# Eps of every layer norm as two constant groups in its statistics, with a new static order

### What is the reference?

```
xn = layernorm(x)                                  # (x - mean) / sqrt(var + 1e-5)
s = tanh(concat(xn, causal_attention(xn)) @ w_out.T + b_out)
y = xn
for l in range(2):
    q, k, v = heads(shift_token(y) @ wqkv[l])      # 8 heads of 64
    q, k = rotary(l2norm(q) * qs), rotary(l2norm(k) * ks)
    y = y + local_attention(q, k, v) @ wo[l]       # windows of 64, with the window before
    h = shift_token(y)
    h = (h - mean(h)) / sqrt(var(h) + 1e-5) * ln_g + ln_b
    a, g = split(h @ w1[l] + b1[l])
    y = y + (a * gelu(g)) @ w2[l] + b2[l]
out = x + s * silu(y)
```

### What does the change do?

The statistics of each layer norm get room for two more groups behind the pair that bn_stats writes. Each has no elements, a mean of 0 and a sum of squares of D * EPS / 2. bn_aggr reads all four groups, and what it gives as variance has eps in it. POOL's addition of eps, its tile and its semaphore go away. The places of nearly all steps in ORDER change too; the diff shows only the lists below.

```diff
 ORDER = {
-        "keep_busy": [..., 82, 83, 85, 87, 88, 123, 124, 125],
-        "k_project": [34, 66, 107, 159, 266, 330, 387, 447],
-        "keep_busy_late": [588, 589, 592, 595],
-        "exp_table": [423],
-        "round_weights": [171, 243, 253],
-        "dec_exps": [104, 173],
-        "exps_even": [141, 191, 220, 305, 366, 432, 470, 513],
-        "exps_odd": [146, 198, 227, 311, 370, 437, 475, 519],
-        "tanh": [468, 507],
-        "gelu": [235, 241, 246, 285, 294, 298, 347, 349, 358, 402, 405, 413, 494, 497, 509, 541, 544, 552, 555, 561,
-        567, 584, 587, 591],
-        "silu_tanh": [535, 573, 580, 597],
-        "inverse_std": [16, 22, 80, 91, 209, 263, 314, 375, 446, 517, 533, 568],
-        "split_weights": [201, 247, 268],
-        "k_inverse": [56, 144, 180, 230, 279, 356, 400, 463],
-        "q_inverse": [96, 127, 161, 211, 288, 346, 421, 452],
+        "keep_busy": [..., 66, 67, 72, 86, 97, 98, 109, 116],
+        "k_project": [36, 68, 112, 163, 261, 332, 384, 451],
+        "keep_busy_late": [531, 572, 574, 595],
+        "exp_table": [9],
+        "round_weights": [140, 175, 184],
+        "dec_exps": [110, 180],
+        "exps_even": [148, 196, 252, 312, 366, 428, 471, 513],
+        "exps_odd": [158, 204, 259, 321, 380, 441, 474, 518],
+        "tanh": [142, 225],
+        "gelu": [234, 235, 243, 289, 290, 298, 351, 352, 361, 412, 413, 422, 483, 496, 498, 534, 541, 551, 562, 569,
+        571, 584, 586, 588],
+        "silu_tanh": [536, 575, 590, 597],
+        "inverse_std": [18, 26, 87, 93, 215, 263, 323, 383, 442, 512, 544, 563],
+        "split_weights": [236, 249, 275],
+        "k_inverse": [106, 150, 193, 255, 308, 374, 401, 480],
+        "q_inverse": [71, 125, 173, 224, 284, 341, 414, 465],
...
-        stats = sb("stats", [P, NT + TILES, 6])
+        stats = sb("stats", [P, NT + TILES, 12])
         mean_var = sb("mean_var", [P, NT + TILES, 2])
-        var_eps = sb("var_eps", [P, NT + TILES])
...
             def inverse_std(i):
 
                 pool.wait_ge(aggregated, i + 1)
-                pool.tensor_scalar(var_eps[:, i:i + 1], mean_var[:, i, 1:2], EPS, None, ALU.add).then_inc(var_made, 1)
-                pool.wait_ge(var_made, i + 1)
-                pool.tensor_tensor(rstd[:, i:i + 1], var_eps[:, i:i + 1], minus_half[:, 0:1],
+                pool.tensor_tensor(rstd[:, i:i + 1], mean_var[:, i, 1:2], minus_half[:, 0:1],
                                    ALU.pow).then_inc(rstd_made, 1)
...
             dve.memset(act_set[:], 0.0)
+            extra = stats[:, :, 6:12].rearrange("p i (g k) -> p i g k", k=3)
+            dve.memset(extra[:, :, :, 0:2], 0.0)
+            dve.memset(extra[:, :, :, 2:3], D * EPS / 2)
...
-                dve.bn_stats(stats[:, u, :], x_in[:, u, :]).then_inc(in_measured, 1)
+                dve.bn_stats(stats[:, u, 0:6], x_in[:, u, :]).then_inc(in_measured, 1)
...
-                dve.bn_stats(stats[:, NT + n, :], ffn_banks(n)[0][:, 0:D]).then_inc(ffn_measured, 1)
+                dve.bn_stats(stats[:, NT + n, 0:6], ffn_banks(n)[0][:, 0:D]).then_inc(ffn_measured, 1)
```

More of the change, by code:

```diff
@@ L50 @@
 ORDER = {
-        "keep_busy": [1, 2, 3, 4, 5, 6, 7, 8, 9, 11, 12, 14, 17, 19, 20, 21, 24, 25, 27, 30, 31, 32, 33, 36, 37, 39,
-        40, 41, 42, 43, 44, 46, 47, 48, 50, 51, 58, 59, 64, 65, 73, 74, 82, 83, 85, 87, 88, 123, 124, 125],
-        "x_transpose": [26, 49, 95, 105, 258, 315, 374, 427],
-        "k_project": [34, 66, 107, 159, 266, 330, 387, 447],
[L55 to L73, removed]
-        "keep_busy_late": [588, 589, 592, 595],
-        "exp_table": [423],
-        "round_weights": [171, 243, 253],
@@ L77 @@
[L77 to L83, removed]
-        "win_masks": [94],
-        "dec_exps": [104, 173],
-        "dpT_copy": [113, 185],
-        "q_copy": [116, 154, 195, 257, 329, 384, 444, 483],
-        "k_copy": [129, 166, 208, 267, 336, 396, 457, 491],
@@ L89 @@
-        "exps_even": [141, 191, 220, 305, 366, 432, 470, 513],
-        "exps_odd": [146, 198, 227, 311, 370, 437, 475, 519],
-        "p_copy_even": [160, 204, 251, 324, 389, 448, 485, 525],
-        "p_copy_odd": [163, 210, 264, 333, 393, 455, 487, 532],
-        "tanh": [468, 507],
-        "o_copy": [187, 237, 291, 355, 426, 480, 505, 550],
-        "norm_copy": [217, 276, 327, 388, 467, 529, 546, 578],
-        "gelu": [235, 241, 246, 285, 294, 298, 347, 349, 358, 402, 405, 413, 494, 497, 509, 541, 544, 552, 555, 561,
@@ L97 @@
-        567, 584, 587, 591],
-        "silu_tanh": [535, 573, 580, 597],
[L99 to L122, removed]
-        "inverse_std": [16, 22, 80, 91, 209, 263, 314, 375, 446, 517, 533, 568],
-        "split_weights": [201, 247, 268],
-        "k_sum": [63, 135, 190, 240, 318, 368, 407, 477],
-        "k_inverse": [56, 144, 180, 230, 279, 356, 400, 463],
@@ L135 @@
-        "in_aggregate": [13, 18, 75, 81],
-        "ffn_aggregate": [206, 261, 312, 373, 443, 516, 530, 564],
+        "keep_busy": [1, 2, 3, 4, 5, 6, 7, 8, 10, 11, 13, 14, 17, 19, 20, 21, 23, 25, 27, 29, 32, 33, 34, 35, 38, 39,
+        41, 42, 43, 45, 49, 50, 52, 53, 54, 56, 58, 60, 62, 63, 64, 65, 66, 67, 72, 86, 97, 98, 109, 116],
+        "x_transpose": [28, 44, 101, 111, 253, 313, 372, 432],
+        "k_project": [36, 68, 112, 163, 261, 332, 384, 451],
+        "q_project": [46, 89, 124, 154, 264, 324, 388, 443],
@@ new lines @@
+        "dec_tokens": [73, 149],
+        "dec_query": [76, 135],
+        "v_project": [81, 104, 143, 216, 309, 367, 439, 482],
+        "dec_scores": [102, 171],
+        "dec_transpose": [119, 187],
+        "q_transpose": [117, 151, 190, 250, 315, 377, 447, 481],
+        "dec_context": [131, 194],
+        "k_transpose": [130, 169, 208, 273, 330, 396, 454, 492],
+        "scores": [137, 179, 233, 287, 348, 408, 462, 497],
+        "p_transpose_even": [159, 201, 257, 319, 381, 438, 476, 519],
@@ new lines @@
+        "p_transpose_odd": [166, 213, 269, 336, 393, 449, 484, 522],
+        "apply_values": [176, 222, 285, 345, 405, 466, 506, 529],
+        "output": [198, 242, 305, 362, 423, 494, 524, 549],
+        "shift": [206, 254, 314, 373, 429, 504, 533, 556],
+        "norm_transpose": [220, 271, 328, 391, 456, 520, 553, 570],
+        "up": [226, 229, 240, 278, 281, 294, 338, 343, 357, 399, 403, 419, 470, 472, 490, 527, 537, 547, 558, 564,
+        567, 581, 582, 585],
+        "down": [247, 300, 364, 425, 510, 561, 576, 592],
@@ new lines @@
+        "keep_busy_late": [531, 572, 574, 595],
+        "exp_table": [9],
+        "round_weights": [140, 175, 184],
+        "token_shift": [31, 47, 103, 128, 256, 316, 376, 436],
+        "k_square": [40, 74, 118, 177, 283, 344, 390, 460],
+        "dxw_copy": [79, 155],
+        "q_square": [51, 100, 136, 164, 270, 331, 404, 448],
+        "dq_copy": [83, 145],
+        "dec_masks": [59],
+        "v_copy": [90, 114, 152, 221, 329, 375, 446, 500],
+        "win_masks": [94],
+        "dec_exps": [110, 180],
@@ new lines @@
+        "dpT_copy": [127, 189],
+        "q_copy": [122, 156, 200, 268, 327, 385, 450, 489],
+        "k_copy": [132, 174, 214, 279, 335, 402, 458, 495],
+        "exps_even": [148, 196, 252, 312, 366, 428, 471, 513],
+        "exps_odd": [158, 204, 259, 321, 380, 441, 474, 518],
+        "p_copy_even": [167, 210, 265, 337, 392, 453, 485, 525],
+        "p_copy_odd": [170, 217, 277, 342, 397, 455, 493, 526],
+        "tanh": [142, 225],
+        "o_copy": [192, 238, 302, 358, 420, 491, 521, 545],
@@ new lines @@
+        "norm_copy": [223, 274, 333, 395, 463, 523, 555, 577],
+        "gelu": [234, 235, 243, 289, 290, 298, 351, 352, 361, 412, 413, 422, 483, 496, 498, 534, 541, 551, 562, 569,
+        571, 584, 586, 588],
+        "silu_tanh": [536, 575, 590, 597],
+        "in_stats": [12, 16, 77, 82],
+        "in_norm": [22, 30, 95, 105],
+        "hT_rest": [262, 322, 382, 440],
+        "tables": [37, 55, 123, 126],
+        "k_rope": [48, 96, 133, 185, 286, 360, 400, 464],
+        "k_sums": [75, 85, 129, 205, 304, 346, 394, 473],
@@ new lines @@
+        "k_clip": [84, 91, 160, 230, 306, 370, 398, 477],
+        "q_sums": [61, 108, 141, 168, 276, 334, 406, 457],
+        "dec_bias": [92, 157],
+        "q_clip": [69, 121, 161, 211, 280, 339, 410, 461],
+        "q_rope": [70, 113, 147, 172, 282, 340, 421, 452],
+        "dec_max": [107, 178],
+        "dec_inverse": [120, 195],
+        "dec_add": [138, 199],
+        "max_even": [144, 191, 241, 299, 356, 418, 467, 505],
+        "max_odd": [153, 197, 245, 307, 371, 437, 469, 508],
+        "x_add": [203, 248, 311, 369, 427, 499, 528, 554],
@@ new lines @@
+        "ffn_stats": [209, 258, 318, 378, 431, 507, 540, 559],
+        "ffn_norm": [219, 267, 326, 387, 445, 517, 550, 566],
+        "hidden": [237, 239, 246, 292, 296, 301, 353, 359, 363, 415, 417, 424, 487, 501, 503, 543, 548, 552, 565,
+        573, 578, 587, 589, 593],
+        "ffn_add": [251, 310, 368, 430, 515, 568, 583, 596],
+        "half_answer": [538, 579, 591, 598],
```

(16 more changed lines are left out.)

### What did one profiled run look like?

The page is one execution under the profiler, slowest core; times in us unless marked ns, Lnnn a source line. Parts: engine busy times, 40 slices in busy tenths (PEclk is TensorE's granted clock), DMA queues, the critical chain, the costliest instruction groups (busy, mean ns, idle before and its releaser), DMA issues.

```text
span 117.0 us, 3182 instructions; the slowest of 8 cores (116.6 to 117.0 us)
## 1 busy us (share of the span) xinstructions
PE 107.7 (92%) x1122; PEld 85.8 (73%) x1122; DVE 79.7 (68%) x221; ACT 87.5 (75%) x217; POOL 78.5 (67%) x87
## 2 busy tenths in 40 slices
PE   5999999999997999999899999989699999989780
PEld 4665756767896878789788888769488977878650
DVE  1439896992966855599739955895992184555762
ACT  4044699499796799929997999899849979982440
POOL 0507999999999998789848993995999102501200
PEclk9999999999999999999999999999999999999998
DMA  3799995310000001200000004000000021000010
GB/s 70 170 282 305 306 284 177 109 34 0 8 0 0 6 0 42 49 6 3 0 0 6 0 3 91 8 0 0 0 6 0 0 59 38 0 22 6 3 45 22
DMA packets 3887, 6.32 MB, mean 54 GB/s; under 512 B 558, under 2 KB 1966, under 8 KB 3872
## 3 DMA queue, kind: packets, MB, share of 16 engines
q1 hardware_dynamic: 3872, 6.12, 18.9%
HBM read 4.79 MB, written 0.26 MB: 43 GB/s over the span
## 4 chain that ended last, share of the span: by engine, by line
PE 42%; POOL 29%; ACT 10%; DVE 9%; issue 7%; DVEq 0%; ACTq 0%; POOLq 0%
PE psum L1136 6%; POOL k_rnorm L455 6%; POOL q_rnorm L461 6%; PE psum L915 4%; POOL qa L467 4%; POOL ka L486 4%; POOL ka L480 3%; PE psum L1067 3%; ACT prob L584 3%; PE psum L950 3%; POOL qa L473 3%; PE psum L1084 3%; PE psum L1046 2%; PE psum L1075 2%; POOL wqkv_lo L449 2%
## 5 line engine op out<-in xcount | busy, mean ns | idle before, releaser
L584 ACT ACTIVATE prob<-psum,nmax 128x128 f32<-128x128 f32 x64 | 17.5, 387 | 1.7 <-DVE nmax L787 1.5
L455 POOL TENSOR_TENSOR k_rnorm<-k_ssq_c,minus_half 128x8 f32<-128x8 f32 x8 | 13.1, 1643 | 6.7 <-DVE k_ssq_c L748 6.7
L1136 PE MATMUL psum<-hnT,w_sb 128*114 128x128 f32 (+1 forms) x96 | 13.8, 280 | 0.7 <-ACT hnT L608 0.7
L461 POOL TENSOR_TENSOR q_rnorm<-q_ssq_c,minus_half 128x8 f32<-128x8 f32 x8 | 13.2, 1645 | 0.1
L1136 PEld LDWEIGHTS psum<-hnT,w_sb 128*114 128x114 f32 (+1 forms) x96 | 11.5, 178 | 2.0 <-ACT hnT L608 1.2
L945 PE MATMUL psum<-wqkv_sb,hT 128*128 128x512 f32 x24 | 12.4, 609 | 0.0
L440 POOL TENSOR_SCALAR var_eps<-mean_var 128x1 f32<-128x1 f32 x12 | 2.7, 222 | 14.4 <-DVE mean_var L699 14.4
L620 ACT ACTIVATE gl<-psum,b_sb 114x128 f32<-114x128 f32 (+1 forms) x24 | 8.5, 367 | 4.5 <-PE psum L1136 4.2
L467 POOL TENSOR_TENSOR qa<-qa,qb 128x512 f32<-128x512 f32 x8 | 10.2, 1270 | 1.9 <-DVE qb L771 1.9
L787 DVE TENSOR_REDUCE nmax<-psum 128x4 f32<-128x512 f32 x16 | 10.4, 681 | 1.0 <-PE psum L1037 1.0
L836 DVE SCALAR_TENSOR_TENSOR hidT<-psum,b_sb,gl 114x128 f32<-114x128 f32 (+1 forms) x24 | 7.9, 345 | 3.8 <-ACT gl L620 3.5
(11 more groups left out here) (130 smaller groups left out, 303.2 us busy)
## 6 DMA issues: line engine op xcount, KB each, us to landing
wqkv_sb<-in_wqkv SPq DMA_DIRECT2D x6, 256.0 KB, 9.5
v_mid<-v_sb SPq DMA_DIRECT2D x8, 130.0 KB, 2.3
w_sb<-in_w SPq DMA_DIRECT2D x1, 682.0 KB
wo_sb<-in_wo SPq DMA_DIRECT2D x1, 512.0 KB, 10.2
late_sb<-in_late SPq DMA_DIRECT2D x1, 450.5 KB, 9.1
decode_sb<-in_decode SPq DMA_DIRECT2D x1, 448.0 KB, 7.2
rotate_sb<-in_rotate SPq DMA_DIRECT2D x2, 192.0 KB, 5.2
w_sb<-in_w SPq DMA_DIRECT2D x1, 342.0 KB
```

The source lines that it names most:

```text
L455: pool.tensor_tensor(k_rnorm[:, n % NT, :], k_ssq_c[:, n % 2], minus_half[:], ALU.pow).then_inc(k_rnorm_ready, 1)
L461: pool.tensor_tensor(q_rnorm[:, n % NT, :], q_ssq_c[:, n % 2], minus_half[:], ALU.pow).then_inc(q_rnorm_ready, 1)
L584: ins = act.activation(prob[:, n % 2, e, j * P:(j + 1) * P], S[e][:, j * P:(j + 1) * P], ACT.Exp, bias=nmax[:, n % 2, e, j:j + 1])
L1136: ins = pe.matmul(bank[0:H, cols], w1_sb[:, l, f], hnT[:, n % 2], start=True, stop=True)
```

### How fast was the old version?

| | before |
|---|---|
| median of 3 runs | 119.11 us (119.02 to 119.79) |
| span of the profiled execution | 117.0 us (cores 116.6 to 117.0) |
| granted TensorE clock, mean of each core | 0.996 to 1.000 |
| busy: PE, ACT, DVE, POOL | 107.7, 87.5, 79.7, 78.5 us |
| chain that ended last, by engine | PE 42%, POOL 29%, ACT 10%, DVE 9%, issue 7% |

### Did it help?

New time over old: 1.0038, so close to no change.

| | before | after |
|---|---|---|
| median (20 runs each) | 119.19 us | 119.62 us |
| ratio after to before | | 1.0038, 95% interval 1.0027 to 1.0048 |
| span of the profiled execution | 117.0 us | 117.8 us |
| busy: PE, ACT, DVE, POOL | 107.7, 87.5, 79.7, 78.5 us | 107.6, 89.8, 80.3, 75.7 us |

The change makes the kernel 0.4% slower, though POOL has 2.8 us less to do. ScalarE has 2.3 us more; the change adds two table loads of 1.28 us each.

The account below looks back on a forecast made before the run. POOL was taken to bound 9.4 to 46.8 us, mostly TensorE after 47 us. Savings of 0.9 and 0.3 us less 0.1 us, put at 1.1 to 1.2 us off 119.11 us, gave 117.9 us (116.0 to 120.0, 8 in 10).

Parts of the forecast that it names:

- The rest of the order moves the time by up to 1 us either way: New places of the steps, table loads aside: expected to shift the time by up to 1 us in either direction.
- Three additions of eps lie on the POOL part of the chain: Additions at 13.55, 14.39 and 36.05 us, in the POOL-bound first third: removing them was to save 0.9 us.
- The last tile has nothing to hide behind: At the kernel's end, the last tile's normalization waits for POOL's power: the shorter layer norm was to save 0.3 us.
- The added table loads are hidden: ScalarE near 40 to 54 us: two added loads of 1.28 us each, expected to fall mostly in idle time.
- The longer aggregation costs at most 0.03 us, the fills nothing: Layer-norm statistics: aggregation reads 12 numbers instead of 6, 0.1 us back in all; two fills precede the first tile.
- The sums: Whole kernel: savings of 0.9 and 0.3 us less 0.1 us, given as about 1.1 to 1.2 us.
- The strongest way to a slower kernel: Both added loads delay work TensorE awaits and POOL's saving is lost: 120.5 us; slower by over 1% had chance 0.22.

### Why was the prediction wrong?

The measured ratio is 1.0038 (1.0027 to 1.0048), 0.4% slower, where 117.9 us and 1% faster was forecast. **The main cause is the new order, which the prediction had counted at nothing, within 1 us either way.** With the order alone the kernel took 121.34 us, 1.0159 of the time before (1.0139 to 1.0179), 1.9 us slower. In the profiles 1.4 to 1.7 us of that arise ahead of the attention result of the last tile (tile 7) and 0.5 us behind it. The constant groups make up for the first part and not for the second, so **what is left in the whole change are the 0.5 us of the last steps.**

The new order puts the last attention steps of tile 7 ahead of the feed-forward projections of tile 6. Tile 6 is then normalized at 105.64 us instead of 102.28, and its projections run between the steps of tile 7. From the attention result of tile 7 to the last addition the kernel takes 7.71 us in place of 7.23. A kernel with the constant groups, the old order up to about 100 us and the new one behind measured 1.0037 of the time before (1.0005 to 1.0068), and with the old order throughout 0.9992 (0.9977 to 1.0007). This stretch took 7.22 or 7.23 us on every core of each kernel with the old end, and 7.71 to 7.73 us on every core of each with the new end and the constant groups. How the 0.5 us divide within the last steps (tile 6's down-projection, two filler matmuls, ScalarE's order) was not isolated.

Point by point:

- **"The rest of the order moves the time by up to 1 us either way, for its main sequence stays the same": this step failed, and it set the sign.** The order alone cost 1.9 us. The sequence is not the same where it matters. The order of tiles 6 and 7 at the end is another one. And VectorE waits for POOL's inverse root ahead of each of the first five normalizations of the feed-forward parts (0.47 to 1.01 us, 3.4 us in all), where before it waited ahead of three of the eight (2.2 us in all). With the constant groups each of the five waits is 0.31 to 0.36 us shorter, and the whole change comes out 1.2% faster than the order alone. That these waits are what the first part of the order costs is not shown: they add up to 1.7 us less with the groups, where the kernel gains 1.4 us, but no run changes them alone.
- **"Three additions of eps lie on the POOL part of the chain, which gives 0.9 us": this step failed for the order of before, on whose profile it was worked out.** The size of each saving was right (an addition of 222 ns, 0.3 us with the way to the power). What failed is that time off one chain is time off the end. With the constant groups alone the kernel took 119.41 us, ratio 0.9992 (0.9977 to 1.0007). The chain's share of POOL fell from 29% to 8% and that of TensorE rose from 42% to 61% while the time stayed: two chains of nearly the same length ran side by side up to about 35 us. Behind that, POOL's gain became a longer wait for ScalarE's rounded weights, 0.60 us in place of 0.27. Under the new order the groups did bring 1.2%, about the size that was forecast, but not by those three additions: there the waits of VectorE for POOL are others. That the sizes agree is luck.
- **"The last tile has nothing to hide behind, another 0.3 us": this step failed too.** The row it went by shows only that the last normalization lies on the chain of waits; the step ahead of it there is VectorE's own, not POOL's. POOL's power ended at 109.12 us. VectorE was busy with the addition of tile 5 until 109.30 us in the kernel before, and started the last normalization at 109.22, overlapped with its end. TensorE was busy with the down-projections until 109.63 and transposed at 109.67. With the constant groups and that addition moved behind the normalization, the latter came 0.24 us sooner after its statistics and the time did not change (1.0010, 0.9981 to 1.0040).
- **The added table loads are hidden: right.** There are twelve loads of 1.28 us in place of ten. With the two added ones gone (tanh in place of gelu for one tile) the kernel took 1.0058 of the time before (1.0038 to 1.0079), not less than the whole change. The Trainium skill ("ScalarE: Activation LUTs", What ACT_TABLE_LOAD costs) gives about 1283 ns for a load, and the trace agrees. The same section adds a drain of about 1380 ns to each switch; here the traces show none: the load at 43.56 us starts 0.02 us after a gelu's end, and an exponential starts at 44.85, 0.01 us after the load's.
- **The longer aggregation costs at most 0.03 us, the fills nothing: right.** 209 against 182 ns; the two fills are over at 1.46 us, and VectorE then waits for the first input tile until 3.47 us.
- **The sums.** 0.9 + 0.3 - 0.1 is 1.1 us, not 1.1 to 1.2. The strongest way to a slower kernel was put on the table loads and on POOL giving back its saving; 120.5 us for it still takes off the saving of 1.2 us that it says is lost. Neither was the cause: the loads cost nothing, and POOL's saving was worth more under the new order than under the old.

One thing stays open. Which steps of the first part of the new order cost the 1.4 to 1.7 us that the constant groups make up was not isolated. Both kernels that put the old end behind it got worse (1.0228 and 1.0122), for their last attention result came 2.0 and 1.3 us later than in the whole change (core 0). The one with the old first half had its tanhs in another place than either order (1.0018, 0.9982 to 1.0055).

### What carries over to other kernels?

A chain of waits names one chain; before its shares are summed, look at what the other engines do in the same stretch, and count a saving only as far as the next engine leaves slack. Of a change that also has a new static order, time the order alone first, and look above all at its last steps: which tile's work stands between the last tile's steps. An edit and a new order are worth timing apart, since here the one was worth nothing under the old order and 1.2% under the new.

### What did the runs show of the hardware?

VectorE can be held up by POOL without a semaphore between them. Two products of 128x128, both operands in SBUF, took 0.49 to 0.52 us on every core of the five kernels that begin in the order of before, where they ran beside POOL's power on 128x8. In the five kernels that begin in the new order and leave the products in place, they stood right behind the key rotation, whose end starts POOL's addition of 128x512 (1.27 us), and took 1.56 to 1.58 us on each core. One of the two accounts for all of it: in the whole change on core 1 the products of this line took (ns minimum/median/maximum)

```profile
L692 DVE TENSOR_TENSOR rope_l<-rotate_sb x4: 281/289/1375, 7.4 to 9.9; 128x128 f32<-128x128 f32 x4
```

and with the table moved, on core 0,

```profile
L688 DVE TENSOR_TENSOR rope_l<-rotate_sb x4: 282/284/292, 8.1 to 12.2; 128x128 f32<-128x128 f32 x4
```

On core 7 of the whole change the two products end at 10.84 us (9.27 + 1.57), just behind POOL's addition (9.43 + 1.27, 10.70). The Trainium skill ("SBUF — State Buffer", Who interferes with whom) says that a VectorE instruction with two SBUF inputs contends with a POOL instruction that reads SBUF, and that the order of issue decides which of the two is blocked. For the addition the trace agrees with that: the products waited for its end. The rotations, which read PSUM and SBUF, kept their 0.67 to 0.69 us throughout, in the kernel before also beside the same addition. For POOL's power the trace does not agree, though it reads SBUF too. In the kernel before on core 0 the second product ran while a power was under way and was not held up:

```profile
9.18 0.51 DVE L693 TENSOR_TENSOR rope_l<-rotate_sb 128x128 f32<-128x128 f32 x2
...
9.34 1.65 POOL L455 TENSOR_TENSOR k_rnorm<-k_ssq_c,minus_half 128x8 f32<-128x8 f32 x1 [3.71 <-DVE k_ssq_c L748]
```

In the whole change the 1.1 us so lost cost nothing in the end: with the two products moved away from the addition the time was the same (1.0039, 1.0005 to 1.0073, against 1.0038), and VectorE waited for ScalarE and for a transfer instead.
